# One program for the output projection and the mixture of experts, with expert 0's first token lists closed early

**Profile.** How to read it: one execution, slowest core, us unless ns; L and a number is a source line. 1 busy time by engine, 2 the same in 40 slices (tenths; PEclk the granted TensorE clock), 3 DMA queues, 4 the chain that set the end, 5 groups by cost and what they waited for, 6 DMA issues and landing times. The chain is left out here.

```text
span 1729.5 us, 29727 instructions
## 1 busy us (share of the span) xinstructions
PE 1634.5 (95%) x11177; PEld 1460.6 (84%) x11178; DVE 1060.4 (61%) x2335; ACT 865.1 (50%) x1874; POOL 426.5 (25%) x685
## 2 busy tenths in 40 slices
PE   6899999999999999999999999789769999999997
PEld 3899999999999999999999999678648778888885
DVE  6577777777677677677667766848724424234331
ACT  5456665665656566565665656625324333224231
POOL 4122222222222222222222222233511221222211
PEclk7899999999999999999999999889879999999999
DMA  7010010010010010010010000284345534253322
GB/s 251 1 47 7 9 47 6 10 44 10 9 44 10 10 44 10 7 47 9 7 47 10 6 18 7 82 291 141 92 174 155 147 96 142 49 146 93 89 43 37
DMA packets 66587, 107.75 MB, mean 62 GB/s; under 512 B 17720, under 2 KB 39232, under 8 KB 66432
## 3 DMA queue, kind: packets, MB, share of 16 engines
q1 hardware_dynamic: 49408, 59.99, 11.5%
q0 software_dynamic: 8512, 17.39, 5.7%
q10 hardware_dynamic: 8544, 28.71, 4.6%
HBM read 82.59 MB, written 23.48 MB: 61 GB/s over the span
## 5 line engine op out<-in xcount | busy, mean ns | idle before, releaser
L1777 PE MATMUL ps_h<-w,x_rowsT 128*128 128x512 f32 x1152 | 279.2, 399 | 1.5 <-DVE x_rowsT L1724 1.4
L1313 DVE TENSOR_TENSOR pT_l<-ps_ring,pT_h 125x448 fp32r<-125x448 f32 x384 | 237.8, 619 | 63.5 <-ACT pT_h L1199 62.7
L1777 PEld LDWEIGHTS ps_h<-w,x_rowsT 128*128 128x128 f32 x1152 | 215.1, 189 | 52.9 <-DVE x_rowsT L1724 1.8
L1457 PE MATMUL ps_ring<-ident,prob 112*125 112x112 f32 x1536 | 228.7, 272 | 1.2 <-DVE pT_l L1313 1.0
L1152 POOL TENSOR_SCALAR prob<-prob,rsum 112x746 f32<-112x746 f32 x256 | 227.5, 902 | 0.0
L1231 ACT ACTIVATE prob<-ps_s,nmax 112x746 f32<-112x746 f32 x256 | 226.1, 885 | 0.0
L1148 POOL TENSOR_TENSOR prob<-ipa_exp,rsum 112x8 f32<-112x8 f32 x128 | 25.8, 202 | 802.1 <-DVE rsum L1346 802.1
L1457 PEld LDWEIGHTS ps_ring<-ident,prob 112*125 112x125 f32 x1536 | 207.9, 189 | 5.1 <-DVE pT_l L1313 1.8
L1199 ACT CAST pT_h<-ps_ring 125x448 fp32r<-125x448 f32 x384 | 206.9, 539 | 9.3 <-PE ps_ring L1457 0.8
L1435 PE MATMUL ps_ring<-ctxT_h,weights 128*128 128x376 f32 x768 | 205.8, 349 | 1.3 <-DVE ctxT_l L1295 1.3
L1475 PE MATMUL ps_ring<-pT_h,V 125*128 125x224 f32 x768 | 181.1, 281 | 17.7 <-DVE pT_l L1313 16.6
(11 more groups left out here) (215 smaller groups left out, 3048.9 us busy)
## 6 DMA issues: line engine op xcount, KB each, us to landing
stage<-in_L_ffn_c_fc ACTq DMA_DIRECT2D x6, 2304.0 KB, 8.9
stage<-in_L_ffn_c_proj ACTq DMA_DIRECT2D x6, 1536.0 KB, 9.5
oT_scratch<-oT SPq DMA_DIRECT2D x64, 112.0 KB, 2.3
weights<-oT_scratch SPq DMA_DIRECT2D x7, 1024.0 KB, 6.3
stage<-in_L_ffn_c_fc SPq DMA_DIRECT2D x2, 3072.0 KB, 13.1
ctx_flat<-in_ctx SPq DMA_DIRECT2D x16, 375.0 KB
stage<-in_L_ffn_c_fc ACTq DMA_DIRECT2D x6, 768.0 KB, 5.0
x_flat<-in_x SPq DMA_DIRECT2D x8, 448.0 KB, 13.1
```

The source lines that it names most:

```text
L1313: last = nc.vector.tensor_tensor(pT[1][at], ps[0:KC, 0:4 * TQ].rearrange("p (c n) -> p c n", c=4), pT[0][at].bitcast(F32), ALU.subtract)
L1457: mm = nc.tensor.transpose(ps[0:KC, i * TQ:(i + 1) * TQ], prob[:, u % 2, a, c // 3, c % 3 * KC:(c % 3 + 1) * KC], ident[0:TQ, 0:TQ])
L1777: mm = nc.tensor.matmul(ps_h[:, j], xT[:, a, c], W1[buf][:, m, c, j * 512:(j + 1) * 512], start=(n == 0), stop=(n == 3 * XC - 1))
```

**Old kernel.**

- time, median of 3 runs: 1729.83 us (1729.1 to 1731.75)
- profiled execution: its own time: 1731.26 us
- profiled execution: span: 1729.5 us
- TensorE matmul busy: 1634.5 us, 95%
- VectorE, ScalarE, GpSimd busy: 61%, 50%, 25%
- mean granted TensorE clock: 0.971 of full speed

**Task.**

```python
B, N, D = 8, 224, 512          # 1792 tokens of 512
x = x + _L0_xattn_ref(_layernorm(x), ctx_768, ...)      # ends in: out @ Wo + bo + _lora(out, ...)
x = x + _L0_ffn_ref(_layernorm(x), w_gate, c_fc, c_proj)

def _L0_ffn_ref(x, w_gate, c_fc, c_proj):               # E = 8, d_ff = 1536, so 768 after the gate
    xf = x.reshape(N, d)
    scores = jax.nn.softmax(xf @ w_gate, axis=-1)
    weights, idx = jax.lax.top_k(scores, 2)
    ...                                                  # tokens are gathered by expert
    h = jnp.einsum('ecd,edf->ecf', exp_x, c_fc)
    a, g = jnp.split(h, 2, axis=-1)
    exp_out = jnp.einsum('ecf,efd->ecd', jax.nn.silu(a) * g, c_proj)
    ...                                                  # each row times its weight, added to its token
```

**Modification.** Both stages become one program, `project_and_experts`. Its semaphores and its PSUM banks are laid out together (`ps_h` on the banks of `ps_o` and `ps_t`, and so on), and the small tiles of the experts (token lists, gathered rows, their transposes, the activation, the result) lie on space that the projection has used. Where the barrier stood, there are waits by name. After tile 7 and after tile 9 expert 0's count is raised to at least 128 and 256, so that its first two lists can take no later token. The list of step 0 is read when tiles 0 to 7 are listed, that of step 1 when tiles 8 and 9 are, that of step 2 when all are. Expert 1's weights are loaded from the last pair of tiles on, each half when its staging space is free. On every engine the first work of step 0 is put between the last work of the projection.

```diff
-def experts(nc, dram, const):
+def project_and_experts(nc, dram, const):
...
+        banks = psum("ps_late", [P, 8, 512])
+        ps_o, ps_t = (banks[:, i:i + 3:2] for i in range(2))
+        ps_l, ps_r, ps_u = banks[:, 4:6], banks[:, 6], banks[0:E, 7, 0:STEP]
+        ps_h, ps_y, ps_a, ps_x = banks[:, 0:3], banks[:, 3], banks[:, 4:6], banks[:, 7]
...
         @block.sync
...
-            list_x(0)
-            sp.wait_ge(x_loaded, 16)
+            first_w1, first_w2 = expert_weights(dram, stage, 1)
+            for b in range(GROUPS):
+                if b == GROUPS - 1:
+                    sp.wait_ge(w0_split, FC_PIECES)
+                    sp.dma_start(*first_w1).then_inc(w1_loaded, 16)
+                    rows_stored(8)
+                    sp.wait_ge(listed_0, 16 * 2 * 8)
+                    list_x(0)
+                    sp.wait_ge(w0_split, PIECES)
+                    sp.dma_start(*first_w2).then_inc(w1_loaded, 16)
...
+            rows_stored(10)
+            sp.wait_ge(rows_loaded, 16)
+            sp.wait_ge(listed_1, 16 * 2 * 2)
             list_x(1)
-            for dst, src in expert_weights(dram, stage, 1):
-                sp.dma_start(dst, src).then_inc(w1_loaded, 16)
 
             def body(buf, before, g, e, k):
-                sp.wait_ge(x_loaded, g * 16 + 32)
+                sp.wait_ge(rows_loaded, g * 16 + 32)
+                if isinstance(g, int) and g == 0:
+                    rows_stored(TILES)
+                    sp.wait_ge(listed, 16 * 2 * 4)
+                if isinstance(g, int) and g == 1:
+                    sp.wait_ge(table_ready, 1)
                 list_x(g + 2)
...
         @block.gpsimd
...
             gather(0)
+            list_routed(GROUPS - 2)
             pool.wait_ge(x_turned, 1)
             pool.sem_inc(passed, 1)
             gather(1)
+            list_routed(GROUPS - 1)
+            list_routed(GROUPS)
             pool.wait_ge(x_turned, 2)
             pool.sem_inc(passed, 1)
             gather(2)
...
         @block.scalar
...
             act.sem_inc(y_done, 1)
+            exponentials(GROUPS - 2)
             x_part(0)
+            exponentials(GROUPS - 1)
+            exponentials(GROUPS)
...
         @block.vector
...
+                if g in (3, 4):
+                    step(nc.vector.tensor_scalar(base[:, (g + 1) % 2, 0:1], base[:, (g + 1) % 2, 0:1], float((g - 2) * STEP), None, ALU.max))
...
             x_part(0)
+            choose(GROUPS)
+            place(GROUPS - 1)
+            place(GROUPS)
+            step_table()
...
         @block.tensor
...
+            def first_hidden(j):
+                if j == 0:
+                    pe.wait_ge(w0_split, PIECES)
+                if j == 1:
+                    rank(GROUPS)
+                    pe.wait_ge(xn_copied, TILES - 1)
+                if j == 2:
+                    pe.wait_ge(x2_done, TILES)
+
+            gate(GROUPS - 1)
+            turn(GROUPS)
+            rank(GROUPS - 2)
             turn_x(0)
+            gate(GROUPS)
+            rank(GROUPS - 1)
```

More of the change, by code:

```diff
@@ L1534, in experts @@
-        ps_x = psum("ps_x", [P, 512])
-        ps_a = psum("ps_a", [P, 2, 512])
-        ps_y = psum("ps_y", [P, 512])
+        xr = [sb(f"x_ring{i}", [P, QT, D])[:] for i in range(XRS)]
+        more_xn = sb("more_xn", [P, 2, D])
+        xn = [xn[:, i] for i in range(4)] + [more_xn[:, i] for i in range(2)]
+        bo = sb("bo_sb", [P, D])[:]
+        wg = sb("w_gate_sb", [P, XC, E])
+        eps = sb("eps2", [P, 1])
+        bn = sb("bn2", [P, XNS, 6])
+        mv = sb("mv2", [P, XNS, 2])
+        std = sb("std2", [P, XNS])
@@ new lines, in project_and_experts @@
+        rstd = sb("rstd2", [P, XNS])
+        ones = sb("ones_r", [P, P])
+        tri = sb("tri", [P, P])
+        iota = sb("iota_e", [P, E])
+        logits = sb("logits", [P, TILES, E])
+        top = sb("top", [P, TILES, 8])
+        ids = sb("ids", [P, TILES], I32)
+        token = sb("token", [P, TILES, 2, 2])
+        place_no = sb("place_no", [P, TILES, 2], U32)
+        blank = sb("blank_list", [E * KMAX, STEP, 2])
+        order = sb("token_order", [P, SPARE])
+        number = sb("token_number", [P, SPARE, E, E], F32R)
@@ new lines, in project_and_experts @@
+        posf = sb("posf", [P, 2, QT])
+        thr = sb("thresholds", [1, KMAX])
+        steps = sb("iota_steps", [1, BLOCKS])
+        origin = sb("origin", [P, E])
+        idx = sb("idx", [P, QT, 8], U32)
+        idxf = sb("idxf", [P, QT, 2])
+        hot = sb("hot", [P, 3, 2, QT, E])
+        both = sb("both", [P, 2, QT, E])
+        ahead = sb("ahead", [P, 2, QT + 1, E])
+        base = sb("base", [P, 2, E])
+        slot = sb("slot", [P, QT, E])
+        total = sb("total", [1, E])
+        over = sb("over", [1, E, KMAX])
@@ new lines, in project_and_experts @@
+        w0_loaded = sem("w0_loaded")
+        w0_high = sem("w0_high")
+        w0_split = sem("w0_split")
+        x_loaded = [sem(f"x_in_loaded{i}") for i in range(XRS)]
+        eps_set = sem("eps_set")
+        const_set = sem("const_set")
+        projected = sem("projected")
+        x2_partial = sem("x2_partial")
+        x2_done = sem("x2_done")
+        stats = sem("stats2")
+        var_done = sem("var_done")
+        std_done = sem("std2_done")
+        rstd_done = sem("rstd2_done")
@@ new lines, in project_and_experts @@
+        xn_done = sem("xn2_done")
+        xn_turned = sem("xn2_turned")
+        xn_copied = sem("xn2_copied")
+        gated = sem("gated")
+        logits_done = sem("logits_done")
+        routed = sem("routed")
+        both_ready = sem("both_ready")
+        ranked = sem("ranked")
+        ranks_read = sem("ranks_read")
+        token_ready = sem("token_ready")
+        top_ready = sem("top_ready")
+        expo_done = sem("expo_done")
+        xn_stored = [sem(f"xn_stored{i}") for i in range(XNS)]
@@ new lines, in project_and_experts @@
+        blank_ready = sem("blank_ready")
+        blanked = sem("blanked")
+        spare_chosen = sem("spare_chosen")
+        spare_found = sem("spare_found")
+        spare_ready = sem("spare_ready")
+        spared = sem("spared")
+        listed = sem("listed")
+        listed_0 = sem("listed_for_step_0")
+        listed_1 = sem("listed_for_step_1")
+        table_ready = sem("table_ready")
+        x2_stored = [sem(f"x2_stored{i}") for i in range(XRS)]
+        groups = [(2 * b, 2 * b + 1) for b in range(GROUPS - 1)] + [(TILES - 2,), (TILES - 1,)]
@@ L1558, in experts @@
         y_added = sem("y_added")
+        late = const["weights"]
+        small.close()
+        const["inner"].close()
+        W1 = [w1, ctx.enter_context(nc.sbuf_tensor("w1_1", [P, 2, XC, 2 * F], F32R))]
+        hT = ctx.enter_context(nc.sbuf_tensor("hT", [P, 2, FC, STEP], F32R))
+        held = KV_AT + 3 * CC * ID + PAIRS * 2 * B * IPA + QT * D + KCN * CD - 2 * XC * 2 * F - 2 * FC * STEP
+        ctx.enter_context(nc.sbuf_tensor("held", [P, held], F32))
+        W2 = [w2, ctx.enter_context(nc.sbuf_tensor("w2_1", [P, 2, FC, D], F32R))]
+        xT = late[:, KV_AT + 2 * OC * D:KV_AT + 2 * OC * D + 2 * XC * STEP].rearrange("p (m c t) -> p m c t", m=2, c=XC)
+        xg = const["kipa"][:].rearrange("p s m j -> p (s m j)").bitcast(F32)
+        act_sb = const["x_flat"][:, 0:F]
+        y = const["ctx_flat"][:, 0:D]
+        x_token, y_token = (view["slots"][:, i, 0:2] for i in range(2))
         block = ctx.enter_context(nc.Block())
@@ L1584, in each_step @@
                 for i in range(2):
-                    steps(engine, pair * 2 + (1 + i), 1 - i, body)
-            steps(engine, E - 1, 1, body)
+                    expert_steps(engine, pair * 2 + (1 + i), 1 - i, body)
+            expert_steps(engine, E - 1, 1, body)
         def all_steps(engine):
@@ L1605, in list_x, with rows_stored @@
             def list_x(g):
-                sp.dma_start(x_token[:], rows(g)).then_inc(x_listed, 16)
+                sp.dma_start(x_token, rows(g)).then_inc(x_listed, 16)
             def list_y(g):
-                sp.dma_start(y_token[:], rows(g)).then_inc(y_listed, 16)
-            list_x(0)
-            sp.wait_ge(x_loaded, 16)
+                sp.dma_start(y_token, rows(g)).then_inc(y_listed, 16)
+            def rows_stored(tiles):
+                for i in range(XNS):
+                    sp.wait_ge(xn_stored[i], 16 * len(range(i, tiles, XNS)))
@@ new lines, in _ @@
+            first_w1, first_w2 = expert_weights(dram, stage, 1)
[8 more added lines that the diff above has]
+                    sp.dma_start(*first_w2).then_inc(w1_loaded, 16)
+                if b + 2 < GROUPS:
+                    sp.wait_ge(projected, b * QT + QT)
+                    load_o(b + 2)
+                sp.wait_ge(x2_done, b * QT + QT)
+                sp.dma_start(dram["out_tiles"][b], xr[b % XRS]).then_inc(x2_stored[b % XRS], 16)
+                for q in range(QT):
+                    T = b * QT + q
+                    sp.wait_ge(xn_done, T + 1)
```

(232 more changed lines are left out.)

623 lines of the change are left out of this document (141 added, 482 removed).

**Effect.** Faster: a run takes 1.3% less time than it did.

The changed kernel took 1705.26 us (median of 4 runs, 1702.14 to 1712.35) against 1729.46 us of the kernel before, a ratio of 0.9872 with a 95% interval of 0.9854 to 0.989. It is 24 us faster; the forecast was 1713 us, and its lower bound of 1708 us was passed.

The account below looks back on a forecast made before the run. A chain of short transfers at the seam bounds the kernel: the first hidden product moves from 1269.9 to 1252, less 0.9 for a rank product, a 17 us gain. Predicted 1713 us, between 1708 and 1720; faster 0.95.

Parts of the forecast that it names:

- the forecast sum: At the seam: first hidden product moves from 1269.9 to 1252, less 0.9 for the last rank product, gain 17 us.
- GpSimd's order: New limit at the seam: expert 0's gather follows the scatters of tiles 8 and 9, issued at 1243.
- The gather itself: Expert 0's first rows: 3.3 us to land plus about 1.5 for the weight loads beside it, in at 1247.8.
- The weight load ahead of the list: 3 MB on the list's queue, 10.7 us from near 1227, through by 1241, before GpSimd is free.
- The barrier: Between the two stages: the token list is read only at 1259.66, after the end of the first program.
- The clock: Step 0 of the experts: no gain expected from the clock; 10.68 us, where full speed takes 8.41.
- the last rank product: Routing work at the seam, 0.9 us, that moves into step 0's hidden product and is taken off the gain.
- The step that failed: After the first hidden product TensorE is nearly always busy, so only its earlier start, less work put before it, counts.
- The prediction's other side: Queue and late lists stall steps 0 to 2 by over 17 us, plus a 14 us step: about 1736 us; slower 0.02.

Follow-up runs that it names:

- the same group: Four kernels run together beside the kernel before (1730.71 us): transposed rows 448 bytes lower, kernel before with 448 unused bytes, late lists without the barrier, changed kernel again.
- three other traces of kernels with the barrier: The kernel before with 448, 64 or 128 unused bytes ahead of the transposed rows: 1724.8, 1730.21 and 1728.22 us.
- at 96: The kernel before with 64 unused bytes ahead of the transposed rows: 1730.21 us, one run, beside 1733.2 us.
- at 160: The kernel before with 128 unused bytes ahead of the transposed rows: 1728.22 us, one run, beside 1733.2 us.

**Why the prediction was right in its direction and too small.**

**The main cause.** The kernel became faster because expert 0's first list is read and its rows gathered while the last tiles are still being routed. From the end of the last projection product to step 1 of the experts it took 43.9 us before and 26.5 us after, 17.4 us less (29.1 us when the changed kernel was run again, 14.8 less). With the same merged program but the lists read after all scatters it took 41.3 us (1280.74 - 1239.47), and the kernel took 1721.56 us where the changed one took 1712.51 in the same group. The second cause is placement: the change moved two stationary operands in SBUF, and each of the 31 later steps takes about 0.3 us less.

In that group the 18.2 us between 1730.71 and 1712.51 us split like this: 5.9 us with nothing but 448 unused bytes ahead of those operands in the kernel before (1724.8 us), 3.2 us more with one program and the weights of expert 1 loaded early but late lists (1721.56 us), and 9.1 us more with the early lists. The middle part is not clear of the noise.

**The seam: nearly the forecast sum, in part by luck.** The prediction said that GpSimd's order would be the new limit, with the gather 3.8 us after the last projection product (1243 - 1239.2). It came 4.0 us after it (1239.68 - 1235.67). So the limit was right. The gather itself was mis-sized: the prediction gave it 4.8 us, 3.3 and about 1.5 for the weight loads beside it, and named no row for the 1.5; it took 6.30 us, in the repeat 7.97 us, and 8.48 us in the changed kernel with the transposed rows moved by 448 bytes. The first hidden product was expected 12.8 us after the last projection product and came after 13.7 us, 15.4 in the repeat. In the first trace a shorter step 0 (see the clock below) made up for this, so that 17 us were forecast and 17.4 came; in the repeat step 0 made up for little, and it was 14.8. The Trainium skill says in "DMA: Bandwidth & Descriptors", section "Issuing engines are not separate DMA queues", that transfers from the scalar, sync and gpsimd engines run on the same 16 DMA engines and interleave. By that rule a gather from GpSimd pays for the loads and stores that SyncE has issued; the traces agree, with 6.30 us against 3.27 where the lists were read late and nothing else was moving.

**The weight load ahead of the list: right.** The 3 MB of expert 1's first weights, on the same queue as the token list, were expected to be in before GpSimd was free. They took 12.7 us from 1223.85 and the list followed them; the gather began when the scatters ended, 0.30 us behind the last of them.

**The barrier.** The prediction named the end of the first program as what the list waited for. That was the smaller part at most: without the barrier, but with the late list, the list was read at 1258.53 and the first hidden product came 28.9 us after the last projection product, against 30.7 in the trace of before and 28.8 to 29.6 in three other traces of kernels with the barrier.

**The clock: a small miss in one trace.** No gain was expected in step 0, and 0.9 us more for the last rank product in it. The granted clock was 0.50 of full speed, the 1.2 GHz level, from 1240 to 1250, and 0.78 on the mean of 1250 to 1255; from 1235.67 to 1249.36 TensorE had only small products and waits. The hidden products of step 0 with the rank products among them took 10.1 us (1259.44 - 1249.36), against 10.5 us before (1280.40 - 1269.90) without any. The extra 0.9 us for the rank products did not show. In the repeat the clock was still 0.50 from 1255 to 1260, and they took 11.0 us.

**The step that failed: "From there to the end TensorE is nearly always busy, so the gain is how much earlier that product starts."** A busy engine was taken for an unchanged one. The diff puts `xT` (the transposed rows) and `hT` (the transposed activations) at new addresses, and the prediction has no term for that. A middle step went from 13.70 to 13.40 us, and the stretch from the first product of step 1 to the end from 446.4 to 438.3 us, 8.1 us less (442.3 us in the repeat, 4.2 less). It was shown from both sides: with the transposed rows alone moved 448 bytes lower the hidden products went back from 8.27 to 8.49 us for 36, the result products stayed at 4.22 us, and the kernel took 1716.18 us, 3.7 us more than the changed kernel in the same group, within the spread of its runs; with 448 unused bytes ahead of those tiles the kernel before took 1724.8 instead of 1730.71 us, clear of the noise, with steps of 13.43 us. Not all of the 9 us of shorter steps arrives (31 times 0.3): TensorE's waits for gathered rows after 1283 us were 2.2 us before and 4.4 to 5.9 us in the four traces that had both operands at the faster place.

**The rest is spread.** 3.55 us of the difference between the two first traces lies before the projection ends, and it arises in the first 100 us, in which the diff changes nothing: TensorE began 449 products there before, at a mean granted clock of 0.83, and 489 in the changed kernel's first trace, at 0.93; over all eight traces, whatever the kernel, the last projection product ends between 1235.67 and 1241.25. The changed kernel run again took 1712.51 us (ratio 0.9887, 0.9861 to 0.9913), which is 18.2 us less than the kernel before and inside the forecast range. The first group went 2.7 us past the lower bound of 1708 us, and either the shorter steps or this spread is enough for that. What is certain of the size is the two intervals, a gain of 0.9 to 1.5%.

The prediction's other side, steps that stall for late lists and one added step, did not come: there are still 32 steps, with no wait for rows between step 0 and step 1.

**What to carry to other kernels.**

Where the first work of a stage needs only the first results of the one before, closing those results early can be worth far more than taking the barrier out: here 12 to 15 us of the gap against 0 to 2, and 9 us of the kernel's time against about 3. When a diff moves the operands of the products that fill a long busy stage, the cost of one product is no longer a constant of the profile; look at the addresses, and if the layout is free, try a pad of some hundred bytes ahead of the stationary operand and compare the time from step to step. Expect part of a faster steady stage to go back into transfers that had just fitted. Where two traces of one kernel differ by as much as the effect, compare stretch by stretch, and take a second trace of each side before a stretch is given a value.

**What the runs showed of the hardware.**

The spacing of 128x512 products with a new stationary operand each depends on where that operand lies in its partition. By the start of the tile past a multiple of 512 bytes, 36 hidden products took 8.49 us at 32 (before; also in the changed kernel with the tile moved), 8.45 at 96, 8.34 at 160, and 8.27 to 8.29 at 480. At the granted clock of 1.00 that is 236 down to 230 ns a product. The 18 result products took 4.28 us at 32 and at 96, and 4.21 to 4.22 at 160 and at 480.

The Trainium skill says in "TensorE: Matmul & The Clock Gate", section "Step-by-step: what each phase is for", that loading the next tile's weights doesn't steal SBUF read bandwidth from the running matmul. If nothing else of the load mattered either, a moved stationary operand would change nothing; here it changed a product by 6 ns, and the measurement decides. Whether the reads of the two operands meet in some other way, and why 96 and 160 lie in between, was not settled.

A gather of 128 rows of 2 KB took 3.27 and 3.33 us alone, and 6.30, 7.97 and 8.48 us beside a weight load and stores.
